# GpSimd's gathers in a loop of their own, one turn per batch, with a pacing semaphore that counts to 400

**Profile.** How to read it: one execution, slowest core, us unless ns; L and a number is a source line. 1 busy time by engine, 2 the same in 40 slices (tenths; PEclk the granted TensorE clock), 3 DMA queues, 4 the chain that set the end, 5 groups by cost and what they waited for, 6 DMA issues and landing times.

```text
span 4532.4 us, 57997 instructions
## 1 busy us (share of the span) xinstructions
PE 3262.6 (72%) x13058; PEld 1490.9 (33%) x13058; DVE 3907.6 (86%) x10912; ACT 2166.3 (48%) x4674; POOL 3097.0 (68%) x3204
## 2 busy tenths in 40 slices
PE   2333377777777787877777777778777777787996
PEld 1222233333333333333333333333333333333332
DVE  6555588999989999999999999999899899998776
ACT  4343444555545555555555455555444555453222
POOL 5777777777777777777777777777777777776000
PEclk8555588888888888888988888888888888888998
DMA  5444444545454545445545454455545445543001
GB/s 159 150 150 144 152 143 146 167 153 168 144 166 153 166 150 166 152 151 157 166 154 157 157 164 156 143 166 155 164 149 166 153 152 159 167 154 119 28 19 33
DMA packets 264132, 659.03 MB, mean 145 GB/s; under 512 B 62002, under 2 KB 128691, under 8 KB 247475
## 3 DMA queue, kind: packets, MB, share of 16 engines
q0 software_dynamic: 153600, 419.64, 31.6%
q1 hardware_dynamic: 110258, 236.60, 14.8%
HBM read 605.67 MB, written 50.33 MB: 145 GB/s over the span
## 4 chain that ended last, share of the span: by engine, by line
DVE 31%; DMA 25%; issue 20%; PE 15%; POOL 6%; ACT 3%; DVEq 1%; POOLq 0%; SPq 0%; ACTq 0%
DMA rows<-in_x_dram,idx 24%; PE acc L1291 11%; DVE uv L856 8%; DVE peak L888 8%; POOL rows L517 6%; DVE top L755 3%; DVE key_b L757 1%; PE pB L1248 1%; ACT maskT L570 1%; DVE key_a L757 1%; DVE agg L895 1%; DVE agg L888 1%; DVE sth L935 1%; DVE key_b L770 1%; PE pT L1186 1%
## 5 line engine op out<-in xcount | busy, mean ns | idle before, releaser
L517 POOL DMA_INDIRECT rows<-in_x_dram,idx x3200 | 3096.8, 968 | 1081.1 <-DMA rows<-in_x_dram,idx 934.9
L1291 PE MATMUL acc<-uv,hs 128*65 128x512 f32 x4096 | 2113.0, 662 | 312.6 <-DVE uv L856 312.3
L856 DVE SCALAR_TENSOR_TENSOR uv<-rq,qinv,maskT 128x512 f32<-128x512 f32 x2048 | 1463.2, 737 | 61.2 <-PE rq L1220 48.1
L888 DVE TENSOR_TENSOR peak<-peak,rows 128x512 f32<-128x512 f32 x1408 | 967.0, 687 | 277.6 <-DMA rows<-in_x_dram,idx 268.4
L1291 PEld LDWEIGHTS acc<-uv,hs 128*65 128x65 f32 x4096 | 576.4, 153 | 1514.0 <-issue 1094.8
L1235 PE MATMUL pA<-id,xt 128*128 128x128 f32 x256 | 81.9, 420 | 819.2 <-DVE agg L899 819.2
L659 ACT ACTIVATE xaT<-pA 128x512 f32<-128x512 f32 x128 | 76.4, 597 | 881.3 <-PE pA L1235 875.9
L566 ACT ACTIVATE stage<-pT 128x1024 bf16<-128x1024 f16 x256 | 263.1, 1028 | 443.3 <-PE pT L1186 359.0
L540 ACT ACTIVATE mask_sb<-adj_sb 128x2048 f16<-128x2048 int32 x128 | 243.9, 1905 | 212.1 <-DMA adj_sb<-in_adj_dram 211.9
L1235 PEld LDWEIGHTS pA<-id,xt 128*128 128x128 f32 x256 | 35.3, 194 | 919.4 <-DVE agg L899 498.6
L1248 PE MATMUL pB<-w_sb,xaT 128*128 128x256 f32 x1024 | 270.6, 412 | 12.5 <-ACT xaT L659 12.5
(11 more groups left out here) (114 smaller groups left out, 3700.5 us busy)
## 6 DMA issues: line engine op xcount, KB each, us to landing
adj_sb<-in_adj_dram SPq DMA_DIRECT2D x128, 1024.0 KB, 6.7
rows<-in_x_dram,idx POOLq DMA_INDIRECT x3200
xh_dram<-xh SPq DMA_DIRECT2D x128, 256.0 KB, 2.4
xr<-xh_dram SPq DMA_DIRECT2D x64, 512.0 KB, 4.2
xt<-in_x_dram SPq DMA_DIRECT2D x128, 128.0 KB, 6.6
out_dram<-xr SPq DMA_DIRECT2D x32, 512.0 KB, 4.0
w_sb<-in_L_gnn_W_dram SPq DMA_DIRECT2D x1, 512.0 KB
wcat<-in_L_gnn_W_dram SPq DMA_DIRECT2D x2, 128.0 KB
```

Source lines behind the costliest of these rows:

```text
L517: nc.gpsimd.indirect_dma_start(rows[:, k * C:(k + 1) * C], None, x_rows, bass.IndirectOffsetOnAxis(ap=idx[u][:, k:k + 1], axis=0), engine_ ...
L856: stt = nc.vector.scalar_tensor_tensor(uv[k][:, i, :], rq[:], inv, m, ALU.max, ALU.mult)
L888: top_of = nc.vector.tensor_tensor(into, peak[:, 0:n], new, ALU.max)
L1291: last = nc.tensor.matmul(acc[h % 2][0:HW, :], hs[:, past(quad, u) + jt, h, :], uv[k][:, i, :], start=(jt == 0), stop=(jt == JT - 1))
```

**Old kernel.**

| what | before |
|---|---|
| time, median of 3 runs | 4538.3 us (4529.56 to 4540.33) |
| the profiled execution, its own time | 4534.18 us |
| its span | 4532.4 us |
| VectorE busy | 3907.6 us (86%) |
| TensorE busy | 3262.6 us (72%) |
| GpSimd busy | 3097.0 us (68%), 3200 gathers of 968 ns on average |
| first and last gather start | 24.9 us, 4177.4 us |
| TensorE's granted clock, mean | 0.827 |

**Computes.**

```python
def _L0_gnn_ref(A, X, W, b):
    mask = A != 0
    scores = jnp.where(mask, -jnp.arange(N), -jnp.inf)
    vals, idx = jax.lax.top_k(scores, S)                 # S = 25
    valid = vals > -jnp.inf
    feats = jax.vmap(lambda x, i: x[i])(X, idx)          # the gathers
    feats = jnp.where(valid[..., None], feats, -jnp.inf)
    agg = feats.max(axis=2)
    agg = jnp.where((mask.sum(-1) <= S)[..., None], jnp.maximum(agg, 0.0), agg)
    return relu(concatenate([X, agg]) @ W + b)
...
x = layernorm(x + _L0_gnn_ref(adj, x, L0_gnn_W, L0_gnn_b))
x = layernorm(x + _L1_gnn_ref(x, adj, ...))              # attention, 4 heads of 64
```

**Modification.** GpSimd no longer uses `run_quads`. It has one loop with a turn per batch; a turn is the straight code of 16 tiles, 400 gathers. `s_pace` counts on over the four groups of a batch and is waited for and cleared once at its end. The waits for indices and for free places are the same in number, now all against a register's value. All other engines keep `run_quads`.

```diff
                     for k in range(AT[c], AT[c + 1]):
-                        paced = u * S + k
+                        paced = (quad.first % BQ * QT + u) * S + k
 
                         if paced:
                             pool.wait_ge(s_pace, paced)
...
-                if u == QT - 1:
-
-                    pool.wait_ge(s_pace, QT * S)
+                if quad.first % BQ == BQ - 1 and u == QT - 1:
+
+                    pool.wait_ge(s_pace, JT * S)
                     pool.sem_clear(s_pace)
 
-            run_quads(pool, step)
+            with pool.Fori(0, B) as batch:
+                for part in range(BQ):
+                    for u in range(QT):
+                        step(Quad(pool, batch * BQ + part, part, QUADS - BQ + part), u)
```

**After the run.** The kernel needs nearly the same time, 0.21% less.

| what | before | after |
|---|---|---|
| time, median of 10 runs each | 4536.74 us | 4525.83 us (4521.89 to 4533.35) |
| ratio to before | | 0.9979, 95% interval 0.9971 to 0.9987 |
| the profiled execution, its own time | 4534.18 us | 4533.35 us |
| its span | 4532.4 us | 4531.5 us |
| GpSimd busy | 3097.0 us | 3099.6 us |

The kernel is faster by 0.21%, by the ratio some 9.5 us (the two medians differ by 10.9 us), with an interval from 5.9 to 13.2 us: the right side, but less than half of the 24 us forecast. The profiled execution of after is the slowest of its ten, so the spans of the two traces can't show the gain; the gaps of single gathers can.

A forecast was written before the change was run, and what follows sets the result against it. The prediction took GpSimd's chain of gathers to bound the kernel up to 4177 us. GpSimd would save 20 to 30 us at loop edges, put at 24 us: 4538 less 24 is 4514 us, range 4494 to 4537.

The forecast's parts named there:

- GpSimd's chain of gathers bounds the kernel up to the last gather: Up to 4177 us, 3,200 gathers on GpSimd at 1.25 us each (0.95 us work, 0.30 us wait) make 4,000 us.
- A gap of 1.61 us inside a group: Idle time on GpSimd, also in straight code, expected to stay once per hundred gathers: 32 times 1.3 us excess, 42 us.
- The idle time at the edges before: GpSimd's gaps at edges of four-tile groups: 24 us of issue excess and some 15 us put down to VectorE.
- Eight turns at about 2 us of excess keep 16 us: Edge cost left at the turns of GpSimd's new loop, so that GpSimd saves 20 to 30 us.
- VectorE can follow: In the long middle stretch VectorE waits 63.9 us for rows, busy 3335 of 3613 us, so can take up the gain.
- The way to a slower kernel: GpSimd's longer straight body is fetched worse, one more 3.93 us gap per hundred gathers: 4630 us; slower by over 0.3%: 0.08.

**Why the prediction was right in its direction and wrong in its size.**

The change took 9.5 us off the kernel by the ratio of 0.9979 (medians 4536.74 and 4525.83 us) where 24 us were forecast. That is faster by 0.21%, and the forecast had given faster by over 0.3% the largest chance, 0.62. An edge is here the idle time ahead of every hundredth gather, where a group of four tiles ends; four groups are a batch. The main cause of the measured outcome: 24 edges inside batches lost 25.3 us of GpSimd's idle time with the clearing and the short loop turns, and seven turns of the new, four times longer loop cost 3.6 us each over a plain wait, 25.4 us, where the same seven edges had cost 8.7 us. Together 8.6 us are saved.

- **GpSimd's chain of gathers bounds the kernel up to the last gather, and what it saves shows in the time: right.** Over five variants of the loop, idle time at the edges (one trace each) moved by -30.1 to +10.6 us against the kernel before, and the time by -25.4 to +11.3 us in the same order.
- **A gap of 1.61 us inside a group comes about once per hundred gathers and stays: right.** It stands ahead of the same gathers in all six kernels, with a loop and without. Its price was put at 42 us, as if every gap were of 1.61 us; the 31 inside groups are up to 1.98 us long and cost 45.0 us over plain waits, and two more fall on edges.
- **The idle time at the edges before, put at 24 us of "issue" and 15 us put down to VectorE, 39 us: a little too high.** It is 21.4 + 16.0 = 37.4 us. After the change 3.4 us of it are left at two edges, where a gap of the inner kind falls on the edge, so 34.0 us were to be had, 5 us less than was counted on.
- **"Eight turns at about 2 us of excess keep 16 us": this step failed.** There are seven turns between batches, at 3.53 to 3.69 us of excess each, 25.4 us together, 9.4 us more than was put down. The price of 2 us was taken from no row; it lies between the excess of the shorter edges (0.6 to 1.3 us) and the 3.63 us of the one long turn in the trace of before, where the loop over pairs of batches turns with 3.93 us of idle. That row was the right one to price by: the body of that loop, two single groups and two inner loops of one group each, also holds the code of 400 gathers. Seven times 3.63 us, set against the 34.0 us, would have given 8.6 us. Of the 14.4 us between the forecast sum, 39 less 16 or 23 us, and the 8.6 us saved, 9.4 us are this price and 5.0 us the edges above.
- **VectorE can follow: right.** With no loop on GpSimd, VectorE did the work of the long middle stretch, 3334 us, in 3585 us where it had taken 3613 us before: its idle time fell from 278 to 251 us, and in it the wait for gathered rows from 63.9 to 29.0 us. A few us are lost where GpSimd runs into a pause of VectorE's: 5.0 us in the profiled execution after the change, 7.6 us in that without a loop.
- **The way to a slower kernel, one more gap of 3.93 us per hundred gathers: it didn't come.** Straight code of 400 and of 3,200 gathers ran without any new gap of that size inside it; only the turn back costs. The idea behind it, that a long body is dear where a short one isn't, holds at the turn.

That it's the turn and its length, and neither the clearing nor the loop as such, is shown by four runs. With no loop at all, but the same clearing per 400 gathers, the idle time between batches fell from 3.90 to 0.93 us and the kernel took 4505.28 us (ratio 0.9944). With turns of 200 gathers an edge cost 1.41 us, and with turns of 100 it cost 1.40 us, clearing included. With the loop of 400 and the clearing put back to every 100 gathers, a turn still cost 3.78 to 3.99 us and the kernel was slower than before (ratio 1.0025); it differs from the kernel with turns of 100 in the length of the turn alone.

In the idle gap at a turn of 400 gathers the instruction queue moved two packets of 0.02 MB in all (one packet at a few of the turns), at every such turn of the two kernels that have them; at the 15 turns of 200 gathers it moved none. The Trainium skill, "Runtime: NRT & Kernel Launch", section "Instruction fetch mechanics", says that a taken branch whose target isn't in the current window of two pages forces a fetch before the engine goes on. The trace agrees: about 3.0 us (3.90 less the 0.93 us of the same edge without the branch) stand beside those packets. That the fetch is what fills the 3.0 us is argued from this coincidence; no run here changed the fetch alone.

**What to carry to other kernels.**

Where one engine issues work back to back, every gap at a loop edge is paid in full, so count the edges and price each kind by its own row; a longer unrolled body has fewer edges but each turn may cost more. Price the turn of a new loop by the row of the longest loop already in the trace, not by an average of all edges. Then try the lengths between: here two groups per turn came out ahead of four (0.9965 against 0.9979, with intervals that touch), and straight code ahead of both (0.9944).

**What the runs showed of the hardware.**

- GpSimd's idle time at a loop turn, clearing of a semaphore included, was 1.40 us with 100 gathers in the body, 1.41 us with 200, and 3.8 to 4.0 us with 400. It is flat from 100 to 200 and 2.4 to 2.6 us longer at 400; no length between was run.
- Draining and clearing the pacing semaphore cost the same after 100 gathers (0.92 us of idle) as after 400 (0.93 us), in straight code.
- The instruction queue moved one or two packets in the idle gap of each of the 15 turns of some 400 gathers' code (seven in each of two kernels, one in the kernel before), none at 15 turns of 200 gathers, and one packet each at three of 31 turns of 100.
- A gap of 1.6 to 2.0 us comes ahead of gathers 113, 208, 300, 392, 488, 583, 675, 767 and so on (counted from 0), every 92 to 96 gathers and repeating after 375, in all six kernels whatever the loops are. It costs some 46 to 50 us in each, more than all edges of the kernel before. What sets it wasn't tried.
